# A selective-scan block with a quantised feed-forward: Softplus by ScalarE's own function, each scan in two halves, loops written out

## The edit

Softplus was built from five passes and three VectorE operations per channel block; it becomes one ScalarE function per block, between two table loads per pair. Each scan of 1024 columns becomes two of 512, each with its own carried state, and the C products on VectorE are split alike; the seam's work on ScalarE and GpSimd goes. `DVE_C` lists 45 of 64 units in place of 41. The hardware loops of both stages are written out. The tables that place the steps are drawn anew.

```diff
-                for c in (-1, 0, 1):
-                    body(Chunk(None, c))
-                with eng.Fori(0, (CH - 4) // 2) as i:
-                    body(Chunk(i, 2))
-                    body(Chunk(i, 3))
-                for c in range(CH - 2, CH + 1):
+                for c in range(-1, CH + 1):
                     body(Chunk(None, c))
...
-                    def sp_exp(j, c):
...
-                        act.activation(sp_e[:, :], v[:, :], ACT.Abs).then_inc(S["sp_chain"], 1)
...
-                        act.activation(sp_e[:, :], sp_e[:, :], ACT.Exp, scale=-1.0).then_inc(S["sp_chain"], 1)
...
-                        act.activation(delta[:, p % 2, i, :], sp_e[:, :], ACT.Identity, bias=one[:, 0:1]).then_inc(S["sp_chain"], 1)
...
-                        act.activation(v[:, :], delta[:, p % 2, i, :], ACT.Ln).then_inc(S["ln_done"], 1)
+                    def softplus(p, c):
+
+                        for j in (2 * p, 2 * p + 1):
+                            wait(act, *piece_done("d", j, c))
                         wait(act, S["u_ready"], c.at(PAIRS, p - 1))
+                        wait(act, S["decay_ready"], c.at(2 * UNITS, 2 * N * (p - 1)))
+                        for i in range(2):
+                            b = BANK["d", 2 * p + i]
+                            act.activation(delta[:, p % 2, i, :], work_ps[b][:, :], ACT.Softplus).then_inc(bank_free[b], 1)
+                        act.preload_act_table_set("natural_log_exp_and_others")
...
+                    def save_state(u, i, c):
                         p, n = divmod(u, N)
                         if u in DVE_C:
+                            wait(act, *((S["half_used"], half_used(u, c)) if i == 0 else c_done(u, c)))
+                            act.activation(state[:, 2 * p + i, n:n + 1], decay[u % 2][:, i, T - 1:T], ACT.Copy).then_inc(S["state_saved"], 1)
+                        elif i == 0:
+                            wait(act, S["scan_done"], c.at(2 * UNITS, 2 * u + 2))
+                            act.activation(state[:, 2 * p:2 * p + 2, n], slot[:, u % SLOTS, :, T - 1], ACT.Copy).then_inc(S["state_saved"], 2)
...
-                    def lead_in(u, c):
...
-                        act.activation(first, first, ACT.Identity, bias=lead[:, p % 2, n:n + 1]).then_inc(S["u_led"], 1)
...
+                    def scan(u, i, c):
                         p, n = divmod(u, N)
...
+                        d, h = decay[u % 2][:, i, :], slot[:, u % SLOTS, i, :]
+                        dve.tensor_tensor_scan(d if u in DVE_C else h, d, h, state[:, 2 * p + i, n:n + 1],
                                                ALU.mult, ALU.add).then_inc(S["scan_done"], 1)
...
+                    def times_c(u, i, c):
+                        if i == 0:
+                            wait(dve, *ring_loaded(c_loaded, c, u))
+                        wait(dve, S["scan_done"], c.at(2 * UNITS, 2 * u + i + 1))
+                        op = dve.tensor_tensor(slot[:, u % SLOTS, i, :], decay[u % 2][:, i, :], c_row[:, u % BC_RING, :], ALU.mult)
+                        if i == 0:
+                            op.then_inc(S["half_used"], 1)
+                        else:
+                            op.then_inc(c_row_used[u % BC_RING], 1)
...
             def every_tile(eng, body):
-                for t in range(-2, 3):
-                    body(Chunk(None, t))
-                with eng.Fori(0, (NT - 6) // 2) as i:
-                    body(Chunk(i, 3))
-                    body(Chunk(i, 4))
-                for t in range(NT - 3, NT + 2):
+                for t in range(-2, NT + 2):
                     body(Chunk(None, t))
```

More of the change, by code:

```diff
@@ L61 @@
[L61 to L74, removed]
+    0: [("xd", 0, 0)], 1: [("z_out", 4, 0), ("ln_sum", 2, 1)], 2: [("y_out", 7, -1), ("xd", 1, 0)],
+    3: [("softplus", 1, 0), ("y_out", 6, -1)], 4: [("ln_sum", 3, 1), ("z_out", 5, 0), ("ln_square", 0, 1)],
@@ new lines @@
+    6: [("ln_square", 1, 1)], 7: [("z_out", 6, 0)], 8: [("ln_square", 2, 1), ("xd", 2, 0)],
+    9: [("ln_square", 3, 1), ("z_out", 7, 0), ("seed", 0, 1), ("xd", 3, 0)], 10: [("ln_apply", 0, 1)],
+    11: [("residual", 0, -1)], 13: [("ln_apply", 1, 1)], 15: [("residual", 1, -1), ("ln_apply", 2, 1)],
+    16: [("softplus", 2, 0)], 18: [("ln_apply", 3, 1)], 19: [("y_out", 0, 0), ("y_out", 1, 0)],
+    20: [("residual", 2, -1)], 21: [("silu_z", 0, 0)], 22: [("xd", 4, 0), ("h_out", 2, 1)], 24: [("h_out", 1, 1)],
@@ new lines @@
+    25: [("h_out", 0, 1), ("residual", 3, -1)], 26: [("h_out", 3, 1)], 28: [("in_out", 0, 1)], 30: [("in_out", 1, 1)],
+    31: [("conv_out", 0, 1)], 32: [("conv_out", 1, 1)], 33: [("xd", 5, 0)], 34: [("in_out", 2, 1), ("y_out", 2, 0)],
+    35: [("y_out", 3, 0)], 36: [("in_out", 3, 1), ("conv_out", 2, 1)], 38: [("in_out", 4, 1)], 39: [("softplus", 3, 0)],
+    42: [("conv_out", 3, 1)], 44: [("conv_out", 4, 1), ("in_out", 5, 1)], 45: [("in_out", 6, 1)],
+    46: [("xd", 6, 0), ("conv_out", 5, 1)], 48: [("conv_out", 6, 1)], 49: [("in_out", 7, 1)], 50: [("xd", 7, 0)],
@@ L75 @@
+    51: [("conv_out", 7, 1), ("y_out", 4, 0), ("y_out", 5, 0)], 53: [("silu_x", 0, 1)], 54: [("z_out", 0, 1)],
+    56: [("x_out", 0, 1)], 58: [("softplus", 0, 1)], 60: [("ln_sum", 0, 2)],
+    61: [("ln_sum", 1, 2), ("z_out", 1, 1), ("z_out", 2, 1)], 63: [("z_out", 3, 1)],
 }
 DVE_STEPS = {
-    (0, 0): [("sp_diff", 2, 0)], (0, 1): [("sp_out", 2, 0)], (3, 0): [("gate", 6, -1)], (4, 0): [("sp_sum", 3, 0)],
-    (5, 1): [("sp_diff", 3, 0), ("gate", 7, -1)], (6, 1): [("sp_out", 3, 0)], (15, 1): [("sp_sum", 4, 0)],
@@ L79 @@
[L79 to L83, removed]
@@ L84 @@
-    (58, 0): [("sp_diff", 0, 1)], (58, 1): [("sp_out", 0, 1)], (60, 0): [("sp_sum", 1, 1)],
-    (61, 0): [("sp_diff", 1, 1)], (61, 1): [("sp_out", 1, 1)], (62, 1): [("sp_sum", 2, 1)],
+    (4, 0): [("gate", 6, -1)], (4, 1): [("gate", 7, -1)], (21, 0): [("gate", 0, 0)], (32, 0): [("gate", 1, 0)],
+    (37, 1): [("gate", 2, 0)], (50, 0): [("gate", 3, 0)], (51, 0): [("gate", 4, 0)], (53, 0): [("gate", 5, 0)],
+    (56, 0): [("x_low", 0, 1)],
 }
 POOL_STEPS = {
-    0: [("lead_mul", 0, 0)], 10: [("du", 1, 0)], 11: [("newton", 0, 1)], 16: [("lead_mul", 1, 0)], 23: [("du", 2, 0)],
@@ L89 @@
-    26: [("lead_mul", 2, 0)], 44: [("du", 3, 0)], 47: [("lead_mul", 3, 0)], 63: [("du", 0, 1)],
+    7: [("du", 1, 0)], 10: [("newton", 0, 1)], 24: [("du", 2, 0)], 46: [("du", 3, 0)], 62: [("du", 0, 1)],
 }
@@ L92 @@
 SP_STEPS = {
[L93 to L99, removed]
+    1: [("load_win", 13, 0)], 3: [("load_xr", 1, -1)], 4: [("load_win", 14, 0)], 6: [("load_win", 15, 0)],
+    9: [("load_xr", 2, -1)], 10: [("load_xr", 3, -1)], 17: [("load_win", 0, 1), ("save_x1", 0, -1)],
+    24: [("load_win", 1, 1), ("save_x1", 1, -1)], 30: [("load_win", 2, 1)], 32: [("load_win", 3, 1)],
+    33: [("load_win", 4, 1)], 36: [("load_win", 5, 1)], 39: [("save_x1", 2, -1)], 41: [("load_win", 6, 1)],
+    45: [("load_xr", 0, 0)], 48: [("load_win", 7, 1), ("load_win", 8, 1), ("save_x1", 3, -1)], 51: [("load_win", 9, 1)],
+    52: [("load_win", 10, 1)], 53: [("load_x", 0, 2)], 56: [("load_win", 11, 1)], 59: [("save_bc", 0, 1)],
+    60: [("load_win", 12, 1)],
 }
 DVE_C = (
-    0, 1, 4, 6, 7, 8, 9, 10, 11, 13, 14, 16, 18, 20, 21, 22, 24, 25, 27, 28, 31, 32, 34, 35, 36, 39, 40, 42, 43, 44,
-    45, 47, 48, 50, 52, 53, 56, 57, 60, 61, 62,
+    0, 2, 3, 4, 5, 7, 8, 9, 11, 12, 14, 15, 17, 19, 20, 21, 22, 24, 26, 27, 28, 29, 31, 33, 34, 36, 38, 39, 41, 42, 43,
+    44, 45, 47, 48, 49, 52, 53, 55, 56, 57, 59, 60, 61, 63,
 )
@@ L273, in adaln_block @@
             du = sb("du", [P, 2, 2, T])
-            sp_e = sb("sp_e", [P, T])
             slot = sb("slot", [P, SLOTS, 2, T])
@@ L496, in adaln_block @@
             names = ("x_loaded bc_ready bc_saved cleared ln_ready seed_ready ln_chain xn_ready halo_ready "
-                     "xc_ready zs_ready dt_ready sp_chain sp_sum ln_done sp_diff "
-                     "u_ready ub_ready decay_ready lead_exp lead_cut lead_ready u_led scan_done state_saved "
+                     "xc_ready zs_ready dt_ready "
+                     "u_ready ub_ready decay_ready scan_done half_used state_saved "
                      "sum_done xd_ready rows_seen part_done part_out").split()
@@ L534, in last_pieces, with half_used @@
                 return {BANK[ka]: ka for ka in order}
+            def half_used(u, c):
+                return c.at(len(DVE_C), sum(v <= u for v in DVE_C))
             def c_done(u, c):
                 return c_row_used[u % BC_RING], c.at(UNITS // BC_RING, u // BC_RING + 1)
-            def flat(ap):
-                return ap.rearrange("p a t -> p (a t)")
             def two(row):
@@ L675, in du_of @@
                         wait(pool, S["xc_ready"], c.at(1, 1))
-                        wait(pool, *piece_read("d", 2 * p + 1, c))
+                        for j in (2 * p, 2 * p + 1):
+                            wait(pool, *piece_read("d", j, c))
                         wait(pool, S["ub_ready"], c.at(UNITS, N * (p - 1)))
```

(150 more changed lines are left out.)

14 lines of the change are left out of this document (removed), and 35 rows, old and new, of tables (BANK, PE_STEPS).

## What the kernel has to compute

```python
# x: (1, 8192, 512); D_INNER = 1024, D_STATE = 16, DT_RANK = 32
h = layernorm(x) * (1 + ca) + sa
xc, z = split(h @ W_in.T)
xc = silu(causal_conv4(xc))
dlt, Bm, Cm = split(xc @ W_xproj.T)
delta = softplus(dlt @ W_dt.T + b_dt)
A = -exp(A_log)
# for every channel d and state n, over time:
h[d,n] = exp(delta[d] * A[d,n]) * h[d,n] + delta[d] * Bm[n] * xc[d]
y[d] = sum_n h[d,n] * Cm[n] + xc[d] * D[d]
x = x + ga * ((y * silu(z)) @ W_out.T)
h = layernorm(x) * (1 + cb) + sb
# fp4_linear quantises input and weights in blocks of 16 to FP4 and multiplies
x = x + gb * fp4_linear(silu(fp4_linear(h, w_gate)) * fp4_linear(h, w_up), w_down)
```

## Where the time went without the edit

| what | value |
|---|---|
| time, median of 3 | 5346.54 us (5343.88 to 5351.52) |
| span of the profiled execution | 5344.5 us |
| VectorE busy | 4883.6 us, 91% |
| TensorE busy | 4819.1 us, 90% |
| GpSimd busy | 3924.5 us, 73% |
| ScalarE busy | 3542.1 us, 66% |
| ScalarE seam additions, 128x1, 1024 of them | 289.6 us, 283 ns each |

### One profiled run, no edit

How to read it: one execution, slowest core, us unless ns; L and a number is a source line. 1 busy time by engine, 2 the same in 40 slices (tenths; PEclk the granted TensorE clock), 3 DMA queues, 4 the chain that set the end, 5 groups by cost and what they waited for, 6 DMA issues and landing times. The chain is left out here.

```text
span 5344.5 us, 78097 instructions
## 1 busy us (share of the span) xinstructions
PE 4819.1 (90%) x21964; PEld 3313.7 (62%) x21964; DVE 4883.6 (91%) x4117; ACT 3542.1 (66%) x7757; POOL 3924.5 (73%) x1818
## 2 busy tenths in 40 slices
PE   8789898898988988889898898877999999999999
PEld 3455555555555555555555555555788888888888
DVE  7999999999999999999999999997788888888887
ACT  3777878778788787877877778765444444444442
POOL 5999999999999999999999999997222322223221
PEclk9899999999999999999999999988999999999999
DMA  7555565655555555555555555555001010110100
GB/s 249 173 187 186 179 197 175 190 190 173 192 177 194 190 172 192 179 188 183 185 190 175 192 184 180 184 167 185 27 31 33 29 35 29 31 33 29 35 29 28
DMA packets 402710, 745.76 MB, mean 140 GB/s; under 512 B 44083, under 2 KB 44211, under 8 KB 402198
## 3 DMA queue, kind: packets, MB, share of 16 engines
q1 hardware_dynamic: 401590, 738.08, 42.4%
q0 software_dynamic: 736, 3.41, 0.2%
HBM read 698.05 MB, written 43.26 MB: 139 GB/s over the span
## 5 line engine op out<-in xcount | busy, mean ns | idle before, releaser
L739 POOL TENSOR_TENSOR slot<-du,b_row 128x1024 f32<-128x1024 f32 x1024 | 2396.3, 2363 | 23.6 <-issue 15.5
L1119 DVE TENSOR_TENSOR_SCAN decays<-decays,state,slot 128x1024 f32<-128x1024 f32 x656 | 1539.0, 2346 | 59.1 <-ACT slot L970 58.3
L961 ACT ACTIVATE decays<-delta,rate 128x512 f32<-128x512 f32 x2048 | 1326.9, 679 | 23.8
L1250 PEld LDWEIGHTS y_ps<-ident,slot 128*128 128x128 f32 x8192 | 969.9, 146 | 336.5 <-issue 221.3
L1250 PE MATMUL y_ps<-ident,slot 128*128 128x128 f32 x8192 | 1058.2, 281 | 101.0 <-POOL slot L746 76.4
L1175 PE MATMUL work_ps<-h_t,win 128*128 128x512 f32 x2048 | 962.9, 614 | 83.9 <-ACT zs L839 34.7
L746 POOL TENSOR_TENSOR slot<-slot,c_row 128x1024 f32<-128x1024 f32 x368 | 868.6, 2360 | 131.6 <-ACT state L948 125.4
L1640 POOL TENSOR_TENSOR hq<-hid,qinv 128x1408 f32<-128x1408 f32 x63 | 163.3, 2593 | 1029.9 <-DVE qinv L1666 1029.9
L1119 DVE TENSOR_TENSOR_SCAN slot<-decays,state,slot 128x1024 f32<-128x1024 f32 x368 | 857.2, 2339 | 26.0 <-ACT slot L970 25.9
L1125 DVE TENSOR_TENSOR slot<-decays,c_row 128x1024 f32<-128x1024 f32 x656 | 801.9, 1222 | 54.5 <-DVE decays L1119 0.5
L1175 PEld LDWEIGHTS work_ps<-h_t,win 128*128 128x128 f32 x2048 | 385.9, 196 | 531.8 <-issue 431.2
(11 more groups left out here) (283 smaller groups left out, 7980.9 us busy)
## 6 DMA issues: line engine op xcount, KB each, us to landing
b_row<-b_c_rows SPq DMA_DIRECT2D x1024, 256.0 KB, 3.9
c_row<-b_c_rows SPq DMA_DIRECT2D x1024, 256.0 KB, 3.7
win<-in_w_in SPq DMA_DIRECT2D x256, 256.0 KB, 4.3
xt<-in_x SPq DMA_DIRECT2D x16, 1024.0 KB, 7.4
xr<-in_x SPq DMA_DIRECT2D x64, 256.0 KB, 4.1
x_after_mamba<-xr SPq DMA_DIRECT2D x64, 256.0 KB, 4.3
xa<-x_after_mamba SPq DMA_DIRECT2D x64, 256.0 KB, 2.8
xres<-x_after_mamba SPq DMA_DIRECT2D x64, 256.0 KB, 2.7
```

What stands on the lines that cost most here:

```text
L739: pool.tensor_tensor(slot[:, u % SLOTS, :, :], du[:, p % 2, :, :], two(b_row[:, u % BC_RING, :]), ALU.mult).then_inc(S["ub_ready"], 1)
L961: act.activation(decay[u % 2][:, i, :], delta[:, p % 2, i, :], ACT.Exp, scale=rate[:, 2 * p + i, n:n + 1]).then_inc(S["decay_ready"], 1)
L1119: dve.tensor_tensor_scan(d if u in DVE_C else h, d, h, state[:, 2 * p, n:n + 1], ALU.mult, ALU.add).then_inc(S["scan_done"], 1)
L1250: op = pe.matmul(y_ps[i][:, s, :], slot[:, u % SLOTS, i, s * P:(s + 1) * P], ident[:, :], is_transpose=True, start=False, stop=(n == N - 1 ...
```

## Measured

The edit saved 1.6% of the run time.

The kernel after takes 5262.17 us (5259.28 to 5263.55), the kernel before 5349.03 us in the same comparison: a ratio of 0.984, 95% interval 0.9826 to 0.9854.

The account below looks back on a forecast made before the run. The prediction took VectorE and GpSimd, both nearly full in the scan stage, as the bound. From 5346 us it took 112 for the chunks and 15 for the loops: about 5220 us, 8 times in 10 between 5155 and 5290.

Parts of the forecast that it names:

- VectorE's work: Scan stage, VectorE: 210 us busy a chunk after the change, 4 less than before.
- The C product's wait for its own scan: Scan stage, VectorE: idle before C products, 48.9 us, 3.4 a chunk, goes because the other half's scan lies between.
- Stalls left over: Scan stage: less busy time and the C product's vanished wait together shorten the chunk by 7 us, 112 in 16 chunks.
- Four C products moved from GpSimd to VectorE: Scan stage: GpSimd loses four C products of 2.361 us, 9.4 a chunk, and stays just under VectorE.
- ScalarE's Softplus burst: Scan stage: a Softplus pair with two table loads holds ScalarE about 3.8 us, near what two decay buffers cover.
- Softplus on ScalarE: Scan stage: ScalarE loses four of five Softplus passes, gains eight table loads of 1.283 us a chunk, and has slack.
- The loops: Written-out loops return 15.5 us of GpSimd without a releaser, at no visible cost in the feed-forward stage.
- The way to the other side: Scan stage: half scans' unshrinking 0.3 us and 2 us stalls per Softplus burst add 12 and 8 a chunk; 5400; slower 0.08.

## Afterwards

### Why the prediction was right in direction and too high in gain

The main cause of the measured gain is the joint effect of two parts that bring nothing alone. On the kernel before with its loops written out (5323.5 us), the split of the scans alone, which also takes the seam away, gave 5321.2 us, Softplus by ScalarE's function alone 5342.2 us, and both together 5238.6 us. The kernel was held by two things at about the same length: VectorE's work of 216.9 us a chunk, and the path from GpSimd's B product over ScalarE's seam addition to VectorE's scan. With the path shortened alone VectorE is merely full (idle for 23 of 3100 us); with the work taken off alone, the 184 us that VectorE is given turn into idle, and its waits for the seam's addition grow from 62 to 216 us. Only with both does the chunk fall, from 222.3 to 216.7 us. The whole change adds up so: the loops 21.5 us, the two parts together 85 more; then the list of 45 units in place of 41 gives 21.6 back, and the new tables with Softplus by pairs change 2 us. Joining the scans again in the kernel after, with the seam, took it to 5399.3 us.

- **VectorE's work.** The forecast was 4 us less busy a chunk, 210 in all. Measured: 211.0 (2994.0 of 3100 us, at 218.46 us a chunk), 2.9 less than before. It took 0.116 us as the part of an operation that a split pays again; start to start, two half scans took 2 x 1.183 us where one whole took 2.257, which is 0.11 more. The total was right, with some luck: a half scan's row time was 1.271 us where 1.230 was taken, and neighbours overlapped by about 0.085 us an operation where 0.06 was taken. The Trainium skill ("VectorE: DVE Perf Modes", the section on the TRN2 errata) says that an operation with a source in SBUF runs slower than its specification by a fixed cost per instruction, not by a factor. The trace agrees that part of the time does not shrink with the columns: 1222 ns for a C product of 1024 columns, 2 x 677 for two of 512.
- **The C product's wait for its own scan.** Forecast to vanish, 3.4 us a chunk, which counts only the engine's idle time. It vanished, and was larger: start to start it was 2.452 - 2.257 = 0.195 us, for the 32 C products a chunk that came straight behind their scan, 6.2 us. The split pays for most of its 8.7 us by it.
- **Stalls left over.** This is the step that failed: the sum took 7 us off the chunk and left VectorE's remaining idle at 6 us, with no cause named for it. VectorE's work did fall by 6.8 us a chunk, start to start, but the chunk fell by only 4.5 (222.7 to 218.2): 2.5 us short, 40 us over 16 chunks, nearly the 42 us between 5220 and 5262. The 6 us did not stay, either. Before, 72.9 us of 3100, 5.2 a chunk, were waits for the seam, which the change removes; in their place came 58.3 us of waits of the gates and 46.8 of the scans, 7.4 a chunk together. That 6 was near 7.4 was luck.
- **Four C products moved from GpSimd to VectorE.** The forecast counted their cost and took GpSimd's relief as needed to keep it below VectorE. With the split, Softplus and the loops in place, on the tables of before, and only this list changed, 41 units with their C product on VectorE took 5238.6 us and 45 took 5260.2: the other list cost 21.6 us. The two lists also differ in which units they name, so how much of it is the four products and how much their places is open. In the faster of the two GpSimd was 97.7% busy (3028.04 of 3100 us). The new tables were not run with 41 units.
- **Where the stalls show is not where they come from.** In the kernel after, the first two gates of a chunk wait 3 us for TensorE; with three gates placed later the steady chunk was 218.46 us, as without the shift, and the scans waited instead (91.5 us for the decays), the time 5273.7 us. With the old tables and Softplus block by block it was 218.46 again. Three kernels with different stalls and one chunk time have the list of 45 units in common. Which chain of hand-overs sets it was not isolated, and the waits do not point to one: in the kernel after TensorE waited 164.2 of 3100 us for Softplus to free a bank of PSUM, on the old tables GpSimd's B products waited 58.0 us for TensorE.
- **ScalarE's Softplus burst.** The forecast called 3.8 us, a pair of Softplus with its two table loads, near what two decay buffers cover. In the kernel after, TensorE stopped longer than that behind it: both work banks of PSUM hold inputs of Softplus until ScalarE has come to it. TensorE's waits for it from 500 to 3600 us (us in total, times, longest us):

```profile
PE work_ps L1100 <- ACT delta L846: 125.6, 28, 5.8
...
PE work_ps L1154 <- ACT delta L846: 38.6, 14, 3.0
```

  One line of the timeline (start, us, what, idle before), and the granted clock behind it and in a later stretch (PEclk is the third number from the end):

```profile
1673.80 6.45 PE L1100 MATMUL work_ps<-h_t,win 128*128 128x512 f32 x8 [5.64 <-ACT delta L846]
```

```profile
1674.00:1680.80 6.80, 6.80 (x15) 3.15 (x16) 5.02 (x7) 4.18 (x9) 6.80 (x4) 0.60 0.76 254
1686.00:1690.00 4.00, 4.00 (x12) 1.80 (x11) 4.00 (x5) 1.64 (x4) 1.81 (x1) 1.00 0.12 40
```

  After 5.64 us of idle eight matmuls took 6.45 us at a mean granted clock of 0.60, mostly the 1.2 GHz level, where the same eight take 3.60 at 1.00, the 2.4 GHz level. Its price is not known: the kernel with 45 units, Softplus block by block and the old tables took 5260.2 us, so the pairing and the new tables together changed 2 us, and neither was run alone.
- **Softplus on ScalarE.** Forecast as affordable; it was. A function takes 595 ns, a table load 1283. The Trainium skill ("ScalarE activation tables: per-element evaluation and per-set limits", the section "What a function is on this engine") gives 1283 ns between functions of different sets; the trace agrees.
- **The loops.** Forecast: 15 us, from GpSimd's stops in the scan stage, and nothing in the feed-forward. Measured alone: 21.5 us, of which the trace puts 6.0 in the scan stage and 14.3 behind it. The size was near, the place mostly wrong.
- **The way to the other side.** The forecast's strongest case for a slower kernel had half scans with 0.3 us that do not shrink and 2 us of stall for every Softplus burst, and put the time at 5400 us. Its own terms, 12 and 8 us a chunk over 16 chunks, come to 320 us above 5220, so 5540. The first term measured 0.11; a slowdown by the second did not show in the time.

### What to carry to other kernels

When two engines and the hand-over between them are all near the limit, an engine's freed time is worth nothing until the hand-over is shortened as well, so test the parts of a change alone and together before believing either. Split a scan where the next operation needs its result at once: the halves fill each other's wait of about 0.2 us, which paid here for 6.2 of the 8.7 us a chunk that they cost; the rest of the gain is the seam that goes. Balance two full engines by measured time, not by busy shares: on the same tables, leaving GpSimd at 97.7% and VectorE at 95.3% was 21.6 us faster than relieving GpSimd to 92.8% with VectorE at 96.6%, and moving an operation away from where a stall shows said nothing about its cause.

### What the runs showed of the hardware beside that

With 24 plain VectorE operations of 128x512 a chunk added to the kernel after, with their tensor inputs in SBUF, these took 1403 ns on average beside a busy GpSimd, where C products of the same size with one input in PSUM took 672 in the same kernel (one run); GpSimd's B products went from 2368 to 2452 ns. The Trainium skill ("SBUF — State Buffer", the section "SBUF: two separate sides") says that VectorE and GpSimd share one pair of ports as an exclusive lock, which a VectorE operation with two SBUF inputs takes against a GpSimd operation that reads SBUF. The trace agrees: from 500 to 3600 us, 85 of these operations began with no GpSimd operation running and took 0.66 to 0.68 us; the other 220 began during one, and 217 of them ended 0.54 or 0.55 us after that one's end, however long they had to wait for it. The other way round, GpSimd's products that began during one of them took 2.71 us on average, the others 2.36. All of the kernel's own large VectorE operations in the scan stage have an input in PSUM.
